# Graph attention with a pre-norm on 8 cores: the head's transfers and weight products in another order, with x as one transfer on ScalarE's queue

## The chip, the cores and the metric

One Trainium2 chip, all 8 cores, each with 512 of the 4096 rows of x and all of the weights, keys and values. The metric is the time of one execution in microseconds of device time, on the slowest core. TensorE (PE) multiplies, VectorE (DVE), ScalarE (ACT) and GpSimd (POOL) compute elementwise, and SyncE (SP) issues transfers; 16 DMA engines per core move the data.

## What is computed

```python
h = maximum(layernorm(x), 0)                  # (4096, 512), eps 1e-5
q = h @ Wq.T + bq;  k = key @ Wk.T + bk;  v = value @ Wv.T + bv
scores = (q @ k.T) / 64 * adj                 # (4096, 4096)
scores = where(abs(scores) < 1e-5, -1e9, scores)
out = x + (softmax(scores) @ v) @ Wm.T + bm
```

The kernel never forms k or v. It folds Wk into q (the "Wk product": q Wk, which is then multiplied by the raw keys) and Wm into Wv (the "M product", Wv and Wm multiplied into one 512x512 matrix, applied at the very end).

## The kernel before

Everything is float32. A fast product of float32 data is made of three matmuls in the format fp32r: each operand is divided into a high part (`weight_to_hi`, `piece_to_hi`: ScalarE copies it into fp32r) and a low part (`weight_to_lo`, `piece_to_lo`: VectorE subtracts the high part from the original), and `three` multiplies high by high, high by low, low by high. This is called split below. An unsplit product is one float32 matmul, for which nothing has to be prepared, but which takes TensorE longer and appears in the trace as two records.

A weight matrix is cut into four slices of 128 rows, k = 0 to 3. The head (all before the scores) runs on TensorE in this order, written out by hand:
- `m_product(k)`: slices 0, 1, 2 of Wv and Wm, unsplit (L256 for slice 0, L262 for 1 and 2), into banks 4 to 7 of PSUM;
- L281: 16 transposes of the normed x, a quarter of x (128 rows) at a time;
- `m_product(3)`, split (L243, `solo<-parts`);
- the Wq product, 48 matmuls (L243, `duo<-hq`), and the Wk product, 48 matmuls (L243, `solo<-turned`) into banks 4 to 7, with one matmul for the row term c between (L306).

Then 16 pairs of key blocks (the scores), 16 pairs of value blocks, and the final product with M. Banks 4 to 7 are free for Wk only once M has been copied out of them, by ScalarE and VectorE, into `m_parts`. VectorE writes the statistics of x (`bn`, L552 and L553), ScalarE the square root (L456), VectorE four small steps, and then each of them norms two quarters of x (L567, L459).

The order of the transfers is SP's instruction order: slice 0 of Wm and Wv in three transfers (`opening`, twice, and `opening_rest`), the first quarter of x, slice 1 of Wm and Wv, the other three quarters of x, all further slices one by one, 256 KB each, then the stream of keys and values. Each has its own semaphore. ScalarE takes up its weights in the order of the table WEIGHT_SPLITS: slice 3 of Wm and Wv, Wq, and Wk; `ORDER` gives TensorE the count for which it waits.

Of the kernel before, what the change touches and what calls it, by code (L numbers as in the profile page):

```python
# [27 lines left out]
UNSPLIT = 3  # L28
OPENING = 768
# [7 lines left out]
WEIGHT_SPLITS = [(i, k) for k in range(UNSPLIT, KC) for i in (WM, WV)] + [(i, k) for i in (WQ, WK) for k in range(KC)]  # L37
# [13 lines left out]
def build(nc, x, opening, opening_rest, weights, stream, adj_chunks, vecs_in, bm, out):  # L51
    with ExitStack() as ctx:
# [33 lines left out]
        head_in = [[sem(f"head_in{i}_{k}") for k in range(KC)] for i in range(4)]  # L86
        opening_in = [sem(f"opening_in{n}") for n in range(3)]
        x_in = [sem(f"x_in{t}") for t in range(T)]
# [4 lines left out]
        ident_zero, ident_ready, ones_ready, eps_ready, pool_set = (  # L93
            sem(s) for s in ("ident_zero", "ident_ready", "ones_ready", "eps_ready", "pool_set"))
# [4 lines left out]
        m_ready, m_hi, m_lo = sem("m_ready"), sem("m_hi"), sem("m_lo")  # L99
# [24 lines left out]

        def raw_weight(i, k):


            return scores[:, PAIRS + (2 * k + i if i in (WM, WV) else 4 * i + k), :]


        first_slices = scores[:, PAIRS:PAIRS + 2, :].rearrange("p a b -> p (a b)")
        first_wm = first_slices[:, 0:OPENING].rearrange("p (h c) -> p h c", h=2)[:, :, 0:D // 2]

        def first_wv(d):
            at = d * OPENING // 2 + D // 2 if d < 2 else OPENING + (d - 2) * P
            return first_slices[:, at:at + P]

        def weight_part(i, part, k):
            slot, at = (0, i) if i in (WM, WV) else ((1 if i == WQ else 3) + k // 2, k % 2)
            return parts[:, slot, part, at * CHUNK:(at + 1) * CHUNK]  # L140
# [37 lines left out]
        with nc.Block() as block:  # L178

            @block.sync  # L180
            def _(sp):
                def load_weight(i, k):
                    sp.dma_start(raw_weight(i, k), weights[bass.ts(KC * i + k, P), :]).then_inc(head_in[i][k], 16)  # L183

                def load_x(t):
                    sp.dma_start(rows[:, 0, t, :], x[bass.ts(t, P), :]).then_inc(x_in[t], 16)  # L186
# [26 lines left out]
                for k in range(2, KC):  # L213
                    load_weight(WM, k)
                    load_weight(WV, k)
                for i in (WQ, WK):
                    for k in range(KC):
                        load_weight(i, k)
# [14 lines left out]
                sp.dma_start(rows[:, 0, :, :], x.rearrange("(t p) d -> p t d", p=P)).then_inc(x_again, 16)  # L233
# [6 lines left out]
            def _(pe):  # L240
# [6 lines left out]
                def m_product(k):  # L247
                    for d in range(KC):
                        cut = slice(d * P, (d + 1) * P)
                        if k == 0:  # L250
                            if d != 1:
                                pe.wait_ge(opening_in[min(d, 2)], 16)
                            for h in range(2):
                                if d == 0 and h == 1:
                                    pe.wait_ge(opening_in[1], 16)
                                nc.tensor.matmul(bank(4 + d)[:, h * D // 2:(h + 1) * D // 2], first_wv(d), first_wm[:, h, :],  # L256
                                                 start=h == 0, stop=False)
                        elif k < UNSPLIT:
                            if d == 0:
                                pe.wait_ge(head_in[WM][k], 16)  # L260
                                pe.wait_ge(head_in[WV][k], 16)
                            nc.tensor.matmul(bank(4 + d), raw_weight(WV, k)[:, cut], raw_weight(WM, k), start=False, stop=False)  # L262
                        else:
# [20 lines left out]
                m_product(KC - 1)  # L284

                for k in range(KC):
# [3 lines left out]
                    for o in range(KC):  # L290
# [4 lines left out]
                        if k == KC - 1:  # L295
                            last.then_inc(q_ready, 1)

# [102 lines left out]
            def _(act):  # L400
                def weight_to_hi(i, k):
                    act.wait_ge(head_in[i][k], 16)
                    nc.scalar.activation(weight_part(i, 0, k), raw_weight(i, k), ACT.Copy).then_inc(weight_hi, 1)
# [57 lines left out]
                for k in range(UNSPLIT, KC):  # L461
                    weight_to_hi(WM, k)
                    weight_to_hi(WV, k)
# [7 lines left out]
                for d in range(KC):  # L471
                    act.wait_ge(m_ready, d + 1)
                    nc.scalar.activation(m_parts[:, d, 0, :], bank(4 + d), ACT.Copy).then_inc(m_hi, 1)
# [3 lines left out]
                piece_to_hi(1)  # L477
                act.wait_ge(vecs_here, 16)
                for o in range(KC):
                    act.wait_ge(q_ready, o + 1)  # L480
                    nc.scalar.activation(turned[:, o, 0, :], bank(o), ACT.Identity, bias=vecs[:, 0, o:o + 1]).then_inc(q_hi, 1)
                piece_to_hi(2)
# [66 lines left out]

# [303 lines left out]
```

## Time and profile before

| | us |
|---|---|
| median of 3 runs | 238.7 (238.52 to 239.7) |
| the profiled execution | 238.33 |
| its span on the slowest core (7) | 236.6 |
| spans of the other cores | 235.6 to 236.4 |
| PE busy / DVE / ACT | 228.8 / 193.0 / 137.4 |

The profile is of one execution on its slowest core. "Busy" is the time in which at least one instruction of the engine runs. In the rows below, a time is counted from the first instruction of the span; "idle before <-releaser" is the time in which the engine stood still ahead of an instruction, and what ended it. A group "x12" holds twelve records, and its length reaches from the first start to the last end. The chain of waits goes back from the last instruction to whatever released each step.

### The profile page before, as it was taken

The numbers are of one execution on the slowest core, as the hardware profiler recorded it, in microseconds if no ns is written. First come the engines' busy times: TensorE is split into PE (matmuls) and PEld (weight loads), VectorE is DVE, ScalarE is ACT, GpSimd is POOL, SyncE is SP. The second block draws the span as 40 slices with busy tenths as digits, with TensorE's granted clock in tenths as the row PEclk, the third lists the DMA queues.
The fourth block names the chain that finished last, engine by engine and source line by source line (L and its number), as shares of the span: only waits on it lengthen the run. The fifth ranks groups of instructions, "written<-read, shape, count | busy, mean of one in ns | idle before, by whom it ended". The sixth has DMA issues, their size and how long they took to land.

```text
span 236.6 us, 2732 instructions; the slowest of 8 cores (235.6 to 236.6 us)
## 1 busy us (share of the span) xinstructions
PE 228.8 (97%) x1008; PEld 185.9 (79%) x1008; DVE 193.0 (82%) x208; ACT 137.4 (58%) x153; POOL 1.8 (1%) x10
## 2 busy tenths in 40 slices
PE   4998999999999999999999999999999999999994
PEld 3656887888888888888888888888888878888884
DVE  0449979665989888889886969999997999997952
ACT  2069765628767777667699979757219854001300
POOL 3000000000000000000000000000000000000000
PEclk9999999999999999999999999999999999999999
DMA  5999992265756657493740222224322630000022
GB/s 148 304 310 322 221 320 108 90 155 150 226 152 208 183 175 226 137 265 98 241 166 22 91 90 89 89 91 152 116 93 86 163 106 0 0 0 0 3 89 89
DMA packets 10333, 32.95 MB, mean 139 GB/s; under 512 B 1232, under 2 KB 1872, under 8 KB 9296
## 3 DMA queue, kind: packets, MB, share of 16 engines
q1 hardware_dynamic: 10320, 32.78, 45.3%
q8 instruction: 8, 0.13, 0.2%
q14 instruction: 5, 0.04, 0.1%
HBM read 31.73 MB, written 1.05 MB: 139 GB/s over the span
## 4 chain that ended last, share of the span: by engine, by line
PE 84%; DVE 5%; DMA 3%; ACT 2%; issue 2%; SPq 1%; DVEq 0%; ACTq 0%
PE duo L243 53%; PE solo L243 30%; DMA rows<-x 3%; DVE parts L540 2%; DVE scores L658 2%; ACT rows L459 1%; SPq L186 1%; ACT L456 1%; DVE hq L540 1%; ACT hq L450 0%; DVE sums L673 0%; PE duo L306 0%; SPq L183 0%; DVE solo L684 0%; SPq L205 0%
## 5 line engine op out<-in xcount | busy, mean ns | idle before, releaser
L243 PE MATMUL duo<-hq,parts 128*128 128x512 f32 x480 | 112.3, 390 | 0.0
L243 PEld LDWEIGHTS duo<-hq,parts 128*128 128x128 f32 x480 | 90.0, 188 | 18.6
L243 PE MATMUL solo<-turned,parts 128*128 128x512 f32 x192 | 46.8, 392 | 0.0
L243 PEld LDWEIGHTS solo<-turned,parts 128*128 128x128 f32 x192 | 36.0, 188 | 8.1 <-issue 0.7
L540 DVE TENSOR_TENSOR parts<-raw,parts 128x1024 fp32r<-128x1024 f32 x32 | 38.9, 1217 | 0.0
L243 PE MATMUL solo<-hq,parts 128*128 128x512 f32 x144 | 35.6, 392 | 0.3 <-DVE solo L684 0.3
L423 ACT ACTIVATE parts<-raw 128x1024 fp32r<-128x1024 f32 x32 | 33.4, 1049 | 0.9 <-DMA raw<-stream 0.9
L243 PEld LDWEIGHTS solo<-hq,parts 128*128 128x128 f32 x144 | 26.8, 188 | 6.2 <-DVE solo L684 0.7
L624 DVE TENSOR_TENSOR scores<-duo,rows 128x1024 f32<-128x1024 f32 x16 | 19.6, 1224 | 11.6 <-PE duo L243 11.4
L428 ACT ACTIVATE duo<-row_bc 128x1024 f32<-128x1024 f32 x16 | 16.4, 1027 | 21.6 <-DVE scores L624 21.6
L440 ACT ACTIVATE scores<-scores 128x1024 f32<-128x1024 f32 x16 | 16.9, 1056 | 13.3 <-DVE scores L658 13.2
L639 DVE TENSOR_TENSOR lowest<-lowest,scores 128x1024 f32<-128x1024 f32 x16 | 19.5, 1221 | 0.3
L673 DVE TENSOR_TENSOR sums<-sums,scores 128x1024 f32<-128x1024 f32 x14 | 17.1, 1222 | 0.9
L630 DVE SCALAR_TENSOR_TENSOR scores<-scores 128x1024 f32<-128x1024 f32 x13 | 15.8, 1216 | 0.0
L436 ACT ACTIVATE scores<-scores,steep_bias 128x1024 f32<-128x1024 f32 x13 | 15.0, 1154 | 0.4
L434 ACT ACTIVATE scores<-scores 128x1024 f32<-128x1024 f32 x13 | 13.6, 1046 | 0.0
L243 PE MATMUL duo<-turned,parts 128*128 128x512 f32 x48 | 13.3, 389 | 0.0
L540 DVE TENSOR_TENSOR hq<-scores,hq 128x1024 fp32r<-128x1024 f32 x8 | 9.7, 1218 | 3.4 <-ACT hq L450 3.4
L658 DVE TENSOR_TENSOR scores<-scores,solo 128x1024 f32<-128x1024 f32 x10 | 12.1, 1213 | 0.2 <-PE solo L334 0.2
L528 ACT ACTIVATE turned<-solo 128x512 fp32r<-128x512 f32 x3 | 1.8, 599 | 18.1 <-PE solo L243 18.1
L540 DVE TENSOR_TENSOR turned<-scores,turned 128x1024 fp32r<-128x1024 f32 x8 | 9.7, 1218 | 1.9 <-ACT turned L450 1.9
L243 PEld LDWEIGHTS duo<-turned,parts 128*128 128x128 f32 x48 | 9.0, 188 | 1.9
(98 smaller groups left out, 167.8 us busy)
## 6 DMA issues: line engine op xcount, KB each, us to landing
raw<-stream SPq DMA_DIRECT2D x32, 512.0 KB, 3.7
rows<-adj_chunks SPq DMA_DIRECT2D x8, 1024.0 KB, 6.8
scores<-weights SPq DMA_DIRECT2D x14, 256.0 KB, 8.1
rows<-x SPq DMA_DIRECT2D x4, 256.0 KB, 6.7
rows<-x SPq DMA_DIRECT2D x1, 1024.0 KB, 8.2
out<-rows SPq DMA_DIRECT2D x3, 256.0 KB, 2.1
scores<-opening SPq DMA_DIRECT2D x2, 192.0 KB, 2.6
out_bias<-bm SPq DMA_DIRECT2D x1, 256.0 KB, 15.0
```

The lines of the kernel that those rows point to most:

```text
L243: last = nc.tensor.matmul(to, w(a), m(b), start=start and n == 0, stop=stop and n == len(PARTS) - 1, skip_group_check=seeds)
L423: nc.scalar.activation(piece_part(s, 0), raw[:, s % RAW, :], ACT.Copy).then_inc(piece_hi, 1)
L428: nc.scalar.activation(duo[g % 2][:, :, :], both(row_bc[:, :]), ACT.Copy).then_inc(seeded, 1)
L434: nc.scalar.activation(steep_of(g), pair_of(g), ACT.Abs).then_inc(abs_done, 1)
L436: nc.scalar.activation(steep_of(g), steep_of(g), ACT.Relu, bias=steep_bias[:, :], scale=-STEEP).then_inc(steep, 1)
L440: nc.scalar.activation(pair_of(g), pair_of(g), ACT.Exp, scale=-1.0 / SCORE_DIV).then_inc(exped, 1)
L540: nc.vector.tensor_tensor(to, x, dt_hi.bitcast(F32), ALU.subtract).then_inc(lo_sem, 1)
L624: nc.vector.tensor_tensor(pair_of(g), duo[g % 2][:, :, :], rows[:, c % 2, 2 * (g % 2):2 * (g % 2) + 2, :], ALU.mult).then_inc(scored, 1)
L630: nc.vector.scalar_tensor_tensor(out=pair_of(g), in0=steep_of(g), scalar=PENALTY, in1=pair_of(g), op0=ALU.min, op1=ALU.subtract).then_inc( ...
L639: nc.vector.tensor_tensor(lowest[:, :, :], lowest[:, :, :], pair_of(g), ALU.min).then_inc(low_done, 1)
L658: nc.vector.tensor_tensor(pair_of(g), pair_of(g), both(bank(4 if first else 1)), ALU.subtract).then_inc(shifted, 1)
L673: nc.vector.tensor_tensor(sums[:, :, :], pair_of(0) if g == 1 else sums[:, :, :], pair_of(g), ALU.add).then_inc(summed, 1)
```

## The change

The transfers of the head are cut and ordered anew. Slice 0 comes in two transfers, of 192 and 320 KB. The slices of Wm and Wv with equal k lie side by side in memory and come as one transfer of 512 KB, and so do two slices each of Wq and of Wk. ScalarE issues two of them on its own queue: slice 1, and then the whole x as one transfer of 1 MB whose rows are 8 KB long per partition, with one semaphore. SP waits until slice 1 has landed before it issues the rest, in the order slice 2, Wq, slice 3, Wk.

Slices 1 and 2 are split as slice 3 is, in a slot of their own for slice 1; slices 2 and 3 share one, so that slice 3's high part waits for the product of slice 2 (`m_used`). TensorE's order is now slices 0 and 1, transposes, slice 2, Wq, slice 3, Wk. The copies of M into `m_parts` stand behind those of q on ScalarE and VectorE. ScalarE's first function is a square root of one column. GpSimd sets the constant that it reads ahead of the other constants.

```diff
-WEIGHT_SPLITS = [(i, k) for k in range(UNSPLIT, KC) for i in (WM, WV)] + [(i, k) for i in (WQ, WK) for k in range(KC)]
+WEIGHT_SPLITS = [(i, k) for k in (1, 2) for i in (WM, WV)] + [(WQ, k) for k in range(KC)]
+WEIGHT_SPLITS += [(i, 3) for i in (WM, WV)] + [(WK, k) for k in range(KC)]
@@ SP
-                for n in range(2):
-                    sp.dma_start(first_slices[:, n * OPENING // 2:(n + 1) * OPENING // 2],
-                                 opening[bass.ts(n, P), :]).then_inc(opening_in[n], 16)
-                sp.dma_start(first_slices[:, OPENING:2 * D], opening_rest).then_inc(opening_in[2], 16)
-                load_x(0)
-                load_weight(WM, 1)
-                load_weight(WV, 1)
-                for t in range(1, T):
-                    load_x(t)
...
+                sp.dma_start(home_of(0)[:, 0:OPENING], opening).then_inc(opening_in, 16)
+                sp.dma_start(home_of(0)[:, OPENING:2 * D], opening_rest).then_inc(head_in[0], 16)
+
+                sp.wait_ge(head_in[1], 16)
+                load_weights(2)
+                load_weights(head_piece(WQ, 0))
+                load_weights(head_piece(WQ, 2))
+                load_weights(3)
+                load_weights(head_piece(WK, 0))
+                load_weights(head_piece(WK, 2))
@@ TensorE
-                for k in range(KC - 1):
-                    m_product(k)
+                m_product(0)
+                m_product(1)
...
-                m_product(KC - 1)
+
+                m_product(2)
...
+                m_product(3)
@@ ScalarE
+                act.wait_ge(eps_ready, 1)
+                nc.scalar.activation(std[:, 0:1], eps_bias[:, :], ACT.Sqrt).then_inc(root_there, 1)
+                act.dma_start(home_of(1), weights[0:P, :]).then_inc(head_in[1], 16)
+                act.dma_start(rows[:, 0, :, :].rearrange("p t d -> p (t d)"), x).then_inc(x_in, 16)
                 act.wait_ge(ones_ready, 1)
                 nc.scalar.activation(ones_hi[:, :], ones[:, :], ACT.Copy).then_inc(ones_split, 1)
-                act.wait_ge(eps_ready, 1)
+                weight_to_hi(WM, 1)
+                weight_to_hi(WV, 1)
+                act.wait_ge(root_there, 1)
@@ VectorE
+                weight_to_lo(WM, 1)
+                weight_to_lo(WV, 1)
                 for t in range(T):
-                    dve.wait_ge(x_in[t], 16)
+                    if t == 0:
+                        dve.wait_ge(x_in, 16)
                     link(nc.vector.bn_stats(bn[:, t, :], rows[:, 0, t, :]))
```

TensorE's instructions from its start to the product that follows the transposes; `duo` and `solo` are banks of PSUM, `scores` is where raw weights lie, `parts` the split ones. Before:

```order
L256 MATMUL solo<-scores 128x256 x8
L262 MATMUL solo<-scores 128x512 x8
L281 MATMUL duo<-ident,rows 128x128 x16
L243 MATMUL solo<-parts 128x512 x12
L243 MATMUL duo<-hq,parts 128x512 x48
L243 MATMUL solo<-turned,parts 128x512 x24
```

And now:

```order
L257 MATMUL solo<-scores 128x256 x8
L243 MATMUL solo<-parts 128x512 x12
L279 MATMUL duo<-ident,rows 128x128 x16
L243 MATMUL solo<-parts 128x512 x12
L243 MATMUL duo<-hq,parts 128x512 x48
L243 MATMUL solo<-parts 128x512 x12
L243 MATMUL solo<-turned,parts 128x512 x24
```

One product of a slice is gone from ahead of the transposes, and two stand behind them where one stood.

ScalarE's instructions from its start to the splits behind the normed rows, with the semaphores that each waits for. Before:

```order
L453 ACT_TABLE_LOAD
L453 ACTIVATE ones_hi<-ones 128x128 [waits ones_ready]
L456 ACT_TABLE_LOAD [waits var_ready]
L456 ACTIVATE std<-mean_var,eps_bias 128x4 [waits eps_ready]
L459 ACTIVATE rows<-rows,newton,rstd 128x512 [waits rstd_ready]
L459 ACTIVATE rows<-rows,newton,rstd 128x512
L403 ACTIVATE parts<-scores 128x512 [waits head_in0_3]
L403 ACTIVATE parts<-scores 128x512 [waits head_in1_3]
```

And now:

```order
L460 ACT_TABLE_LOAD
L460 ACTIVATE std<-eps_bias 128x1 [waits eps_ready]
L461 DMA scores<-weights 128x1024
L462 DMA rows<-x 128x2048
L464 ACTIVATE ones_hi<-ones 128x128 [waits ones_ready]
L409 ACTIVATE parts<-scores 128x512 [waits head_in1] x2
L469 ACTIVATE std<-mean_var,eps_bias 128x4 [waits var_ready,root_there]
L472 ACTIVATE rows<-rows,newton,rstd 128x512 [waits rstd_ready]
L472 ACTIVATE rows<-rows,newton,rstd 128x512
L409 ACTIVATE parts<-scores 128x512 [waits head_in2] x2
```

The table load ahead of the second square root is gone, two transfers and two splits have come in ahead of it.

VectorE's first instructions. Before:

```order
L552 BN_STATS bn<-rows 128x6 [waits x_in0]
L553 BN_AGGR mean_var<-bn 128x2 [waits dve_step]
L552 BN_STATS bn<-rows 128x6 [waits x_in1]
L553 BN_AGGR mean_var<-bn 128x2 [waits dve_step]
L552 BN_STATS bn<-rows 128x6 [waits x_in2]
L553 BN_AGGR mean_var<-bn 128x2 [waits dve_step]
L552 BN_STATS bn<-rows 128x6 [waits x_in3]
```

And now:

```order
L554 TENSOR_TENSOR parts<-scores,parts 128x512 [waits weight_hi] x2
L569 BN_STATS bn<-rows 128x6 [waits x_in]
L570 BN_AGGR mean_var<-bn 128x2 [waits dve_step]
L569 BN_STATS bn<-rows 128x6
L570 BN_AGGR mean_var<-bn 128x2 [waits dve_step]
```

Four waits for quarters of x have become one for the whole of it, and the low parts of slice 1 are made ahead of it.

## Rows read from the trace of the kernel before

**Rows 1.** What PE waited for in the whole trace: total us, times, longest.
```profile
PE solo L256 <- DMA scores<-opening: 3.5, 1, 3.5
PE solo L243 <- DVE parts L540: 0.9, 1, 0.9
PE solo L243 <- DVE solo L684: 0.3, 1, 0.3
```

**Rows 2.** PE in order of time: start us, us, instruction, [idle before <-releaser].
```profile
3.48 5.86 PE L256 MATMUL solo<-scores 128*128 128x256 f32 x16 [3.48 <-DMA scores<-opening]
9.18 7.40 PE L262 MATMUL solo<-scores 128*128 128x512 f32 x16
16.42 1.91 PE L281 MATMUL duo<-ident,rows 128*128 128x128 f32 x16
19.21 3.01 PE L243 MATMUL solo<-parts 128*128 128x512 f32 x12 [0.88 <-DVE parts L540]
22.05 11.04 PE L243 MATMUL duo<-hq,parts 128*128 128x512 f32 x48
...
38.48 1.02 PE L306 MATMUL duo<-row_bc,ones 128*128 128x512 f32 x2
```

**Rows 3.** The chain of waits of the head: start us, us, what.
```profile
4.46 7.59 DMA rows<-x
...
12.07 0.70 DVE bn L552
...
13.07 1.28 ACT L456
...
14.36 0.31 ACT std L456
...
15.70 1.52 ACT rows L459 x2
```

**Rows 4.** Issues of transfers by SP in order of time.
```profile
0.74 0.85 SPq L205 DMA_DIRECT2D scores<-opening  x2
...
3.52 1.38 SPq L186 DMA_DIRECT2D rows<-x  x3
```

**Rows 5.** Stretches: length, busy us (instructions) by engine, PEclk, DMA share, GB/s.
```profile
2.00:5.00 3.00, 1.51 (x4) 1.25 (x5) 0.00 (x0) 0.33 (x2) 0.56 (x1) 1.00 0.76 195
5.00:12.05 7.05, 7.05 (x21) 4.71 (x20) 2.51 (x6) 0.00 (x0) 0.00 (x0) 1.00 0.97 305
...
6.00:7.00 1.00, 1.00 (x3) 0.80 (x3) 0.00 (x0) 0.00 (x0) 0.00 (x0) 1.00 1.05 326
...
8.00:9.00 1.00, 1.00 (x7) 0.84 (x5) 0.05 (x1) 0.00 (x0) 0.00 (x0) 1.00 1.00 297
```

**Rows 6.** Single transfers later on: size, us from issue to landing.
```profile
rows<-adj_chunks SPq DMA_DIRECT2D x1, 1024.0 KB, 6.1
...
raw<-stream SPq DMA_DIRECT2D x1, 512.0 KB, 3.6
```

**Rows 7.** DVE in order of time: the statistics of x.
```profile
10.15 0.69 DVE L552 BATCH_NORM_STATS2 bn<-rows 128x6 f32<-128x512 f32 x1 [2.10 <-DMA rows<-x]
...
10.98 0.66 DVE L552 BATCH_NORM_STATS2 bn<-rows 128x6 f32<-128x512 f32 x1
...
12.80 0.18 DVE L553 BATCH_NORM_AGGREGATE mean_var<-bn 128x2 f32<-128x6 f32 x1
```

**Rows 8.** DVE in order of time: m_parts, q, the c row.
```profile
24.02 2.47 DVE L540 TENSOR_TENSOR m_parts<-solo,m_parts 128x512 fp32r<-128x512 f32 x4
...
31.88 2.73 DVE L592 SCALAR_TENSOR_TENSOR turned<-duo,vecs,turned 128x512 fp32r<-128x512 f32 x4 [1.64 <-ACT turned L481]
...
35.36 2.32 DVE L596 SCALAR_TENSOR_TENSOR row_bc<-duo,vecs,row_bc 128x512 f32<-128x512 f32 x3
```

**Rows 9.** ScalarE in order of time: m_parts and q.
```profile
22.16 2.06 ACT L473 ACTIVATE m_parts<-solo 128x512 fp32r<-128x512 f32 x4
...
31.16 2.67 ACT L481 ACTIVATE turned<-duo,vecs 128x512 fp32r<-128x512 f32 x4 [2.96 <-PE duo L243]
```

More of the change, by code:

```diff
@@ L27 @@
 WM, WV, WQ, WK = range(4)
-UNSPLIT = 3
-OPENING = 768
+OPENING = 384
+HEAD = 2 * KC
 RAW = 4
@@ L181, in _, with load_weights @@
             def _(sp):
[L182 to L186, printed above, removed]
+                def load_weights(n):
+                    sp.dma_start(home_of(n), weights[bass.ts(n - 1, P), :]).then_inc(head_in[n], 16)
                 def load_piece(s):
@@ L470, in _ @@
                 weight_to_hi(WQ, 3)
-                for d in range(KC):
-                    act.wait_ge(m_ready, d + 1)
-                    nc.scalar.activation(m_parts[:, d, 0, :], bank(4 + d), ACT.Copy).then_inc(m_hi, 1)
+                weight_to_hi(WM, 3)
+                weight_to_hi(WV, 3)
                 for k in range(KC):
@@ L481, in _ @@
                     nc.scalar.activation(turned[:, o, 0, :], bank(o), ACT.Identity, bias=vecs[:, 0, o:o + 1]).then_inc(q_hi, 1)
+                for d in range(KC):
+                    act.wait_ge(m_ready, d + 1)
+                    nc.scalar.activation(m_parts[:, d, 0, :], bank(4 + d), ACT.Copy).then_inc(m_hi, 1)
+                piece_to_hi(1)
                 piece_to_hi(2)
@@ L580, in _ @@
                 weight_to_lo(WQ, 3)
-                for d in range(KC):
-                    dve.wait_ge(m_hi, d + 1)
-                    less_hi(m_parts[:, d, 1, :], m_lo, bank(4 + d), m_parts[:, d, 0, :])
+                weight_to_lo(WM, 3)
+                weight_to_lo(WV, 3)
                 for k in range(KC):
@@ L593, in _ @@
                                                    in1=turned[:, o, 0, :].bitcast(F32), op0=ALU.add, op1=ALU.subtract).then_inc(q_lo, 1)
+                for d in range(KC):
+                    dve.wait_ge(m_hi, d + 1)
+                    less_hi(m_parts[:, d, 1, :], m_lo, bank(4 + d), m_parts[:, d, 0, :])
                 link(nc.vector.tensor_scalar(row_bc[:, :], bank(0), vecs[:, 1, 0:1], bq_bk[:, :], ALU.mult, ALU.add))
@@ L833 @@
     stream = np.concatenate([keys, values], axis=0)
-    weights = np.concatenate([np.asarray(L0_gnn_Wm).T, np.asarray(L0_gnn_Wv), np.asarray(L0_gnn_Wq).T, np.asarray(L0_gnn_Wk)], axis=0)
+    slices = lambda a: np.asarray(a).reshape(-1, P, D)
+    beside = lambda blocks: np.concatenate([np.concatenate(two, axis=1) for two in zip(blocks[0::2], blocks[1::2])], axis=0)
+    wm, wv = slices(np.asarray(L0_gnn_Wm).T), slices(L0_gnn_Wv)
+    weights = beside([s for k in range(1, KC) for s in (wm[k], wv[k])] + list(slices(np.asarray(L0_gnn_Wq).T)) + list(slices(L0_gnn_Wk)))
     vecs = np.stack([np.asarray(v).reshape(KC, P).T for v in (L0_gnn_bq, L0_gnn_bk, L0_gnn_bv)], axis=1).reshape(P, 3 * KC)
-    wm, wv = weights[0:P], weights[D:D + P]
-    opening = np.concatenate([np.concatenate([wm[:, 0:D // 2], wv[:, 0:P]], axis=1),
-                              np.concatenate([wm[:, D // 2:], wv[:, P:2 * P]], axis=1)], axis=0)
+    opening = np.concatenate([wm[0][:, 0:D // 2], wv[0][:, 0:P]], axis=1)
+    opening_rest = np.concatenate([wm[0][:, D // 2:], wv[0][:, P:]], axis=1)
     x, adj = np.asarray(x), np.asarray(adj)
```

70 lines of the change are left out of this document (33 added, 37 removed).

## The prediction

> **What bounds the kernel now.** I read the waits of PE first: in the whole trace TensorE stands idle before only three instructions, 3.5 us for the first transfer, 0.9 us for DVE in the head, 0.3 us late [rows 1]. So whatever delays PE in the head delays the end by as much, and only the head can be changed. Next, PE in order of time: product k = 0 of Wv and Wm from 3.48, k = 1 and 2 (unsplit) from 9.18, transposes of the normed x from 16.42, product k = 3 (split) from 19.21, Wq from 22.05 [rows 2]. PE looks full, but the 0.88 us of idle time ahead of 19.21 says that at this point it was the follower. The chain of waits shows the leader: the last quarter of x lands at 12.05 (4.46 + 7.59), then its statistics, a table load of 1.28 us, the square root, the factors, ScalarE's two normed blocks until 17.22, and the split of slice 3, for which PE waits [rows 3]. The k = 0 to 2 products are cover below this chain. The path is: x lands (12.05), 7.16 us later product k = 3 starts (19.21), and everything behind it is PE at full occupation.
>
> **The changed chain.** Call X the moment at which x has landed.
> 1. Statistics. Now each quarter of x is counted as it comes and only the last stands behind the landing: 12.07 to 12.98, 0.91 us [rows 3, 7]. With one semaphore for 1 MB all four stand behind it. Two neighbours start 10.98 - 10.15 = 0.83 us apart [rows 7]: 3 x 0.83 = +2.49 us.
> 2. Table load. The square root is now the first function of ScalarE, and no load stands between the statistics and it: 14.36 - 13.07 = -1.29 us [rows 3]. The Trainium skill, ScalarE: Activation LUTs, section "What ACT_TABLE_LOAD costs", gives a switch 1.28 us and a drain of 1.38 us besides. The row shows the square root starting 0.01 us after the load, on an engine that was empty, so I count the row; by the page the sum would be 1.4 us lower.
> 3. From the square root to the first product behind it nothing changes: 19.21 - 14.36 = 4.85 us. So that product starts at X + 0.02 + 3.40 + 0.09 + 4.85 = X + 8.36.
> 4. The moved slice. Before the change three of four slices are multiplied ahead of the chain's end, where they cost nothing; after it only two. Behind it stand k = 2 and k = 3, each 22.05 - 19.21 = 2.84 us [rows 2], so one more: +2.84 us. That slices 1 and 2 are split (12 matmuls, 2.84 us, for 4 in 3.7 us, half of 7.40) saves PE 1.7 us in all, but the saving on slice 1 falls into idle time, and that on slice 2 is inside the 2.84.
>
> Together: change = (X - 12.05) + 2.49 - 1.29 + 2.84 = X - 8.0.
>
> **When x lands.** Ahead of its end stand 192 + 320 + 512 + 1024 = 2048 KB, 2.10 MB, just as many as before. The DMA engines moved 195 GB/s from 2 to 5 us (0.585 MB) and 305 from 5 to 12.05, at 0.97 busy share [rows 5]. The remaining 1.51 MB at 305 take 4.96 us: 9.96. That x3 landed at 12.05 instead is because bytes of later transfers were moved among its own. After the change SP holds the later weights back until slice 1 has landed: its last byte (1.05 MB) at 6.5, landed at about 7.2 (estimate). A transfer of 512 KB takes 3.6 us and one of 1024 KB 6.1 [rows 6], so 1.1 us go by before bytes flow: SP's next slices share the engines from about 8.3. At a third to a half of 305 GB/s for 2.7 us that is 0.27 to 0.41 MB; I take 0.35 MB, 1.15 us more: X = 11.1. That x is issued at about 1 to 2.5 us and not at 4.46 as the last part was [rows 3, 4] gives nothing: the engines were busy. The rule for this is in the Trainium skill, DMA: Bandwidth & Descriptors, section "Issuing engines are not separate DMA queues": transfers issued on several engines interleave on the same 16 engines, and only issue time is saved. The busy share of 0.97 agrees. Another table there, "Rules for kernel authors", wants 1 MiB per transfer for most bandwidth, which would speak for an early X (rival 2).
> Ends: all bytes at 305 GB/s from 2.0 on, with nothing of SP's among them, X = 8.9; the landing of before plus SP's share at the high end (0.25 MB, 0.8 us), X = 12.9. What speaks for the middle is that the slow stretch from 2 to 5 is the start-up of the same first transfers, and the hold by SP is real but ends before x does.
>
> **Sum:** 11.1 - 8.0 = +3.1 us. The profiled execution took 238.33 us (span 236.6), so 241.4; the median of three is 238.7, 0.37 above it, and what I predict is a median: 241.8. The ends of X give +0.9 (239.6) and +4.9 (243.6).
>
> **What I cost at nothing, and its cover.** PE's second matmul waits for 320 KB instead of 192, perhaps until 5.3; then seven of eight matmuls (5.86 us for eight) until about 10.5 and k = 1 until 13.3, while the transposes can't start before X + 5.3 = 16.4. This cover is 3 us thick. The split of slice 1 on ScalarE and DVE lies ahead of x's landing. SP's wait stops six weight transfers and all behind them: slice 2 lands soon after x, Wq (1.05 MB more) at about 15, the rest of the weights by about 20.5 at 305 GB/s; ScalarE asks for them at X + 6.3 = 17.4, 18.6, and from 22 on. m_parts: copied by ScalarE in 2.06 us and by DVE in 2.47 [rows 8, 9]; now behind the q blocks. With E the end of Wq (22.05 + 11.04 = 33.1 before), DVE ends q at E + 1.5 and the m blocks at E + 2.1 to 4.1, wanted at E + 2.84 to 4.97: 0.7 us of cover. The c row on DVE (0.80 + 2.32 us) ends at E + 7.3, wanted at 38.48 - 33.1 + 2.84 = E + 8.2 [rows 2, 8]. The end of the kernel has no slack that would take up 3 us, as rows 1 say.
>
> **Rivals.**
> 1. The clock falls. Up to 7 or 8 us PE starts 3 records a us, and 7 in 8 to 9 [rows 5]: the 256-column matmuls ran at the lower level (1.2 GHz) for the 4.2 us after an idle start of 3.48 us, then at 2.4, though the granted clock reads 1.00. After the change PE idles from 13.3 to 16.4, has 1.91 us of transposes spread over a stretch, and idles again until X + 8.36 = 19.5. For it: 3.1 us is near 3.48, and the slowest of eight cores counts. Against: 0.88 us of idling did nothing, and no row shows a fall in mid-run. Price: 4.2 us at half speed loses 2.1, total +5.2: 243.9. The Trainium skill, TensorE: Matmul & The Clock Gate, Part 1, says that the throttled state is the default to which an idle array returns; that speaks for this rival.
> 2. x arrives as fast as the rows allow, X below 9.2, because the early bytes aren't slow with larger rows and SP's slices come late: +0.9 us, 239.6. No measurable change.
> 3. m_parts comes late: if ScalarE or DVE fall more than 0.7 us behind at the turn from Wq to Wk, PE waits there again. Some +0.5 us more: 242.3.
> 4. Faster: PE becomes the bound. If x landed so early that the chain never leads, PE would run 9.18 + 2.84 + 1.91 = 13.9 and start k = 2 there: 13.9 + 2.84 - 19.21 = -2.4 us, 236.3. The gain passes 0.5% from X = 6.8 down. For it: two issuing queues, everything issued 2 us sooner. Against: 2.10 MB from 2.0 to 6.8 are 437 GB/s, where 305 were moved.
>
> **Chances.** Forecast 0.56, clock 0.20, early x 0.12, late m_parts 0.06, faster 0.06. About 0.5% (1.2 us) is what a measurement of this kernel can tell from none. Faster 0.06, same 0.12, slower 0.82. The range: from the early x (239.5) to most of the clock's case (243.9 and a late X on top): 244.8.
>
> **What would show it.** DVE's first statistics start at X, near 11 and 3.4 us before the square root; no table load at the square root; PE idle about 3 us ahead of the transposes, some 1.3 us more ahead of k = 2 at X + 8.4; then no wait until the scores. A clock that fell shows as 128x512 matmuls at twice their spacing behind 19 us. Wrong if DVE's statistics start before 9, or if the product k = 2 is not the one that waits.

## The result, and the profile after it

The changed kernel took 241.94 us (median of six runs, 241.51 to 242.81), the kernel before, run beside it on the same chip, 239.58 (six runs, 238.52 to 240.26). The ratio is 1.011, with an interval from 1.008 to 1.014: slower by 2.4 us between the medians, and by 2.0 to 3.4 by the interval. The prediction said 241.8, and slower.

The profiled execution took 241.51 us, its span on core 5 is 239.7; before they were 238.33 and 236.6, so the two profiled spans stand 3.1 us apart. The rows are of core 5 unless another is named.

What PE waited for in the changed kernel (total us, times, longest), beside [rows 1]:

```profile
PE solo L257 <- DMA scores<-opening: 4.3, 1, 4.3
PE solo L257 <- DMA scores<-opening_rest: 3.0, 1, 3.0
PE solo L243 <- DVE parts L554: 1.0, 1, 1.0
```

The second, 3.0 us for the rest of slice 0, was not foreseen in that size; before there was no such wait. After the head PE waits only for the same 0.3 us as before (the last of [rows 1]); so what the head loses is lost at the end. PE in order of time, beside [rows 2] (start us, us, instruction, idle before it and what ended that):

```profile
4.29 1.22 PE L257 MATMUL solo<-scores 128*128 128x256 f32 x2 [4.29 <-DMA scores<-opening]
8.51 5.50 PE L257 MATMUL solo<-scores 128*128 128x256 f32 x14 [2.99 <-DMA scores<-opening_rest]
13.65 3.12 PE L243 MATMUL solo<-parts 128*128 128x512 f32 x12
17.05 1.94 PE L279 MATMUL duo<-ident,rows 128*128 128x128 f32 x16 [0.28 <-DVE rows L584]
19.99 2.99 PE L243 MATMUL solo<-parts 128*128 128x512 f32 x12 [1.01 <-DVE parts L554]
22.82 11.04 PE L243 MATMUL duo<-hq,parts 128*128 128x512 f32 x48
33.70 2.88 PE L243 MATMUL solo<-parts 128*128 128x512 f32 x12
36.42 5.60 PE L243 MATMUL solo<-turned,parts 128*128 128x512 f32 x24
41.86 1.02 PE L307 MATMUL duo<-row_bc,ones 128*128 128x512 f32 x2
```

Only two slices (17 us and earlier) stand ahead of the transposes. Behind them come k = 2, Wq, k = 3 and Wk without a gap, and the matmul for the row term c starts at 41.86 where it started at 38.48: 3.38 us later, in a span that is 3.1 longer. The chain of waits, beside [rows 3]:

```profile
1.29 10.44 DMA rows<-x
...
11.76 0.70 DVE bn L569
...
14.86 0.19 DVE mean_var L570
...
15.15 0.31 ACT std L469
...
16.48 1.52 ACT rows L472 x2
```

Four statistics now follow the landing (11.76 to 15.05), no table load stands between them and the square root (15.15), and from there on the steps are as long as they were. The transfers (queue, count, size, us from issue to landing) and the point at which SP goes on after its wait, beside [rows 4, 6]:

```profile
rows<-x ACTq DMA_DIRECT2D x1, 1024.0 KB, 10.4
...
scores<-weights ACTq DMA_DIRECT2D x1, 512.0 KB, 5.7
scores<-opening_rest SPq DMA_DIRECT2D x1, 320.0 KB, 7.3
...
scores<-opening SPq DMA_DIRECT2D x1, 192.0 KB, 3.5
```

```profile
6.57 4.60 SPq L191 DMA_DIRECT2D scores<-weights  x6
```

The 320 KB that PE needs second were issued at 1.17 and took 7.3 us, more than the 512 KB beside them on ScalarE's queue (5.7). They landed at 8.5, 1.9 us after slice 1, which PE needs only behind them. And what the DMA engines moved in two stretches (length, busy us of PE, PEld, DVE, ACT and POOL, PEclk, DMA share, GB/s), beside [rows 5]:

```profile
2.00:5.00 3.00, 0.71 (x2) 0.50 (x2) 0.00 (x0) 0.43 (x3) 0.56 (x1) 1.00 0.90 185
5.00:11.00 6.00, 3.01 (x8) 2.04 (x7) 1.29 (x2) 1.15 (x2) 0.00 (x0) 1.00 1.02 287
```

The cores differ in when x lands. Call X the start of a core's first statistics:

```profile
core 2: 238.6 us, clock 1.000
...
core 5: 239.7 us, clock 1.000
```

```profile
10.66 0.69 DVE L569 BATCH_NORM_STATS2 bn<-rows 128x6 f32<-128x512 f32 x1 [3.06 <-DMA rows<-x]
```

Core 5 has X = 11.76 and a span of 239.7, core 2 X = 10.66 and 238.6. On all eight cores span minus X lies between 227.86 and 227.94 us. That is the path of the forecast, measured eight times: whatever moves X moves the end by as much.

One thing is needed to read what follows: in some runs pairs of cores had a mean granted clock of about 0.88 (spans near 260 us), for four of the kernels below in every run and for a reason that I don't know, so these cores are left out throughout and the spans of the others compared.

### The profile page after: what moved, and what is told of

Its sections match the earlier page's. It is cut to its first block, busy times and chain, and to the rows that moved or that the text cites. A ratio compares the mean times of both kernels' runs of the same rounds, so it can differ in the third digit from the quotient of the medians.

```text
span 239.7 us, 2751 instructions; the slowest of 8 cores (238.6 to 239.7 us)
## 1 busy us (share of the span) xinstructions
PE 228.1 (95%) x1016; PEld 187.6 (78%) x1016; DVE 195.5 (82%) x212; ACT 138.7 (58%) x157; POOL 1.8 (1%) x10
## 4 chain that ended last, share of the span: by engine, by line
PE 84%; DVE 6%; DMA 4%; issue 2%; ACT 2%; DVEq 0%; ACTq 0%
PE duo L243 52%; PE solo L243 31%; DMA rows<-x 4%; DVE parts L554 2%; DVE scores L676 2%; DVE bn L569 1%; ACT rows L472 1%; DVE hq L554 0%; ACT hq L456 0%; DVE sums L691 0%; PE duo L307 0%; DVE solo L702 0%; DVE mean_var L570 0%; ACT parts L409 0%; ACT L460 0%
## 5 line engine op out<-in xcount | busy, mean ns | idle before, releaser
L642 DVE TENSOR_TENSOR scores<-duo,rows 128x1024 f32<-128x1024 f32 x16 | 19.6, 1223 | 11.6 <-PE duo L243 11.4
L446 ACT ACTIVATE scores<-scores 128x1024 f32<-128x1024 f32 x16 | 16.9, 1056 | 13.3 <-DVE scores L676 13.2
L554 DVE TENSOR_TENSOR parts<-scores,parts 128x512 fp32r<-128x512 f32 x14 | 8.8, 686 | 8.4 <-ACT parts L409 8.4
L257 PE MATMUL solo<-scores 128*128 128x256 f32 x16 | 6.7, 593 | 7.3 <-DMA scores<-opening 4.3
L243 PE MATMUL duo<-turned,parts 128*128 128x512 f32 x48 | 13.3, 389 | 0.0
L676 DVE TENSOR_TENSOR scores<-scores,solo 128x1024 f32<-128x1024 f32 x10 | 12.1, 1214 | 0.2 <-PE solo L335 0.2
```

The source lines that it names most:

```text
L243: last = nc.tensor.matmul(to, w(a), m(b), start=start and n == 0, stop=stop and n == len(PARTS) - 1, skip_group_check=seeds)
L446: nc.scalar.activation(pair_of(g), pair_of(g), ACT.Exp, scale=-1.0 / SCORE_DIV).then_inc(exped, 1)
L554: nc.vector.tensor_tensor(to, x, dt_hi.bitcast(F32), ALU.subtract).then_inc(lo_sem, 1)
L642: nc.vector.tensor_tensor(pair_of(g), duo[g % 2][:, :, :], rows[:, c % 2, 2 * (g % 2):2 * (g % 2) + 2, :], ALU.mult).then_inc(scored, 1)
L676: nc.vector.tensor_tensor(pair_of(g), pair_of(g), both(bank(4 if first else 1)), ALU.subtract).then_inc(shifted, 1)
```

## The experiments

"Mean span" is the mean over the cores that held a granted clock of 0.998 or more, over all runs of that kernel, with their number in brackets, beside the same of the kernel before on that chip. Numbers of cores, such as 24 of 30, are counted over all runs too. By this measure the change itself costs 239.48 [45] - 236.66 [54] = 2.82 us; the second number is of the chip of the next experiment, as the spans of the kernel before that ran beside the change are not on record. The kernel before had 236.13 to 236.66 on the four chips of the experiments, so a difference of such means is good to some 0.5 us when it is set beside that of another chip. Span minus X, read within one profiled run, does not have this spread. X is the mean over the eight cores of the profiled run (11.29 for the change, 10.66 to 11.78).

### Everything on one queue

Slice 1 and x are issued by SP, in the order slice 0, slice 1, x, then the wait and the other weights.

```diff
                 sp.dma_start(home_of(0)[:, OPENING:2 * D], opening_rest).then_inc(head_in[0], 16)
+                load_weights(1)
+                sp.dma_start(rows[:, 0, :, :].rearrange("p t d -> p (t d)"), x).then_inc(x_in, 16)
                 sp.wait_ge(head_in[1], 16)
...
-                act.dma_start(home_of(1), weights[0:P, :]).then_inc(head_in[1], 16)
-                act.dma_start(rows[:, 0, :, :].rearrange("p t d -> p (t d)"), x).then_inc(x_in, 16)
```

> The changed kernel with slice 1 and x issued by SP behind slice 0, so that one queue carries everything; same bytes, same order. Theory (the chain from x's landing sets the end): the rest of slice 0 lands near 5.3 us instead of 8.5, TensorE ends its second slice near 13 instead of 16.8, but x lands at 11.7 within 0.6 as before and the product behind the transposes starts 8.3 us later, so the span stays at 239.7 within 0.7 and the time at 241.9. Rival (the two queues starve slice 0, and TensorE's late start is what was lost): 2.5 to 3 us faster, about 239.2.

Measured: the rest of slice 0 now landed at 4.2 to 6.2 us on the eight cores, where it had landed at 6.7 to 8.5. Mean span 239.47 [6] against 236.66 [54], +2.81: as slow as the change. X 11.64, span minus X 227.85 to 227.93 on the cores that kept their clock. So the late slice 0 costs nothing in the end, and neither does the second queue: the rival that put the loss on slice 0 falls. (These are the few cores that kept their clock; the constant span minus X says the same without a mean.)

But only few cores stayed at full clock. Spans and mean granted clock of three of the eight in the profiled run:

```profile
core 1: 241.0 us, clock 0.986
...
core 3: 239.6 us, clock 1.000
...
core 7: 241.2 us, clock 0.986
```

PE on core 1, then on core 3 (columns as above), each with its row of the stretch from 16.9 to 24.5 us:

```profile
16.89 3.64 PE L281 MATMUL duo<-ident,rows 128*128 128x128 f32 x16 [3.29 <-DVE rows L584]
20.19 4.12 PE L245 MATMUL solo<-parts 128*128 128x512 f32 x12
```

```profile
16.90:24.50 7.60, 7.60 (x30) 6.76 (x31) 6.13 (x11) 6.21 (x13) 0.00 (x0) 0.63 0.97 304
```

```profile
16.96 1.94 PE L281 MATMUL duo<-ident,rows 128*128 128x128 f32 x16 [3.05 <-DVE rows L584]
19.91 2.97 PE L245 MATMUL solo<-parts 128*128 128x512 f32 x12 [1.01 <-DVE parts L554]
```

```profile
16.90:24.50 7.60, 6.53 (x36) 5.59 (x37) 6.25 (x11) 7.59 (x15) 0.00 (x0) 1.00 0.99 296
```

With slice 0 early, PE was through with slice 1 early too and stood idle for 3.29 us ahead of the transposes. On core 1 the granted clock of the stretch behind is 0.63, and 0.50 in its first 3.1 us, the lower of the two levels (1.2 and 2.4 GHz); the transposes took 3.64 us for 1.94 and the split product 4.12 for 2.97. Core 3 idled for 3.05 and kept 1.00. The cores that idled for 3.17, 3.29, 3.37, 3.60 and 4.38 us fell (1, 2, 4, 6, 7), those with 2.08, 2.90 and 3.05 did not (0, 3, 5). Over all runs 24 of 30 cores fell: 12 with a mean clock near 0.99 had 240.22, 12 near 0.985 had 241.28, so a fall costs 0.75 or 1.8 us. This is the forecast's first rival. In the changed kernel only 3 of 48 cores had such a fall (0.991 to 0.993, spans 240.1 to 241.0); the late slice 0 cuts the idling there in two (3.0 and 0.28 us on core 5).

### The idling filled

The same with fourteen matmuls of 128 columns, on the block of ones, between slice 1 and the transposes; they are work of no use.

```diff
                 m_product(1)
+                pe.wait_ge(ones_ready, 1)
+                for n in range(14):
+                    nc.tensor.matmul(bank(0)[:, 0:P], ones[:, :], ones[:, :], start=True, stop=True)
                 pe.wait_ge(ident_ready, 1)
```

> The one-queue kernel with 14 extra 128-column matmuls of a constant (3 us of work that the reference doesn't need) between slice 1 and the transposes, where TensorE stood still for 2 to 4 us. Theory (that idling is what lowers the clock, and costs 0.7 to 1.8 us): no core shows a granted clock between 0.98 and 0.995, the transposes take 1.94 us on every core instead of up to 3.65, and all such cores have spans of 239.0 to 239.9. Rival (the clock falls for another reason): half of the cores still at 0.986 to 0.993 and 240 to 241.7.

PE of core 5:

```profile
13.32 3.29 PE L276 MATMUL duo<-ones 128*128 128x128 f32 x28
16.68 1.94 PE L284 MATMUL duo<-ident,rows 128*128 128x128 f32 x16
```

Measured: 13 of the 14 cores counted held 1.00, one had 0.993. Mean span 239.58 [13] against 236.21 [66]. In the profiled run, none of whose cores is among the 14, the transposes still took 1.91 to 1.94 us on six cores; on the two others (2.3 us) the mean clock of the whole run was 0.82. So it was the idling that lowered the clock; the work put into it buys back only what the fall cost, and the head is no shorter.

### Slice 2 back ahead of the transposes

On one queue again. The product k = 2 is made unsplit ahead of the transposes, as in the kernel before, with its slice transferred right behind the wait; k = 3 is split and made between the transposes and Wq (the two omissions in the diff); the splits on ScalarE and DVE are renumbered to match. The copies of M stay where the change put them, behind those of q.

```diff
                 m_product(1)
+                m_product(2)
                 pe.wait_ge(ident_ready, 1)
...
-                m_product(2)
+                m_product(3)
...
-                m_product(3)
```

> The one-queue kernel with slice 2 unsplit and ahead of the transposes, slice 3 split between the transposes and Wq, as the kernel before has it. Theory (a slice moved behind the chain costs its whole product): 2.6 to 2.8 us less than the one-queue kernel, 239.2. Rival (TensorE has as much to do in either order, and slice 2 lands at 13.7, so its product pushes the transposes back): 0 to 1 us less.

PE of core 4:

```profile
13.61 3.70 PE L263 MATMUL solo<-scores 128*128 128x512 f32 x8 [0.64 <-DMA scores<-weights]
...
20.59 2.97 PE L244 MATMUL solo<-parts 128*128 128x512 f32 x12 [1.01 <-DVE parts L554]
...
36.69 5.71 PE L244 MATMUL solo<-turned,parts 128*128 128x512 f32 x24 [2.25 <-DVE m_parts L554]
```

Measured: mean span 239.81 [10], ratio 1.020 (1.016 to 1.023). Missed (2.6 to 2.8 us less were expected, and it is no faster than the one-queue kernel): slice 2 is out of the way of the chain, but Wk's product now waits 2.25 us for m_parts. Product k = 3 ends before Wq starts and not after it, so Wk's product follows Wq's directly, while the copies of M still stand behind those of q. And the clock fell on 16 of 26 cores (their mean span 241.31). In the profiled run the fall follows that wait on four cores (on core 6 the 24 matmuls behind it took 7.31 us instead of 5.71), while the other four waited the same 2.25 us and kept their clock. I had moved one half of a pair. The two belong together: k = 3 behind Wq is what gives the late copies their cover.

The same, with the copies of M back ahead of the splits of Wk, on ScalarE as shown and on DVE likewise:

```diff
                 weight_to_hi(WQ, 3)
+                for d in range(KC):
+                    act.wait_ge(m_ready, d + 1)
+                    nc.scalar.activation(m_parts[:, d, 0, :], bank(4 + d), ACT.Copy).then_inc(m_hi, 1)
...
-                for d in range(KC):
-                    act.wait_ge(m_ready, d + 1)
-                    nc.scalar.activation(m_parts[:, d, 0, :], bank(4 + d), ACT.Copy).then_inc(m_hi, 1)
```

> The one-queue kernel with slice 2 ahead of the transposes, and with the copies of M back ahead of the split of Wk. Theory (in the first attempt the gain of the moved slice was lost because the copies of M stood behind q, and TensorE waited 2.25 us for them): that wait is gone, the product of Wk starts where Wq ends, and the span falls from 239.8 by 2.3 to 237.5 where x lands at the same time. Rival (the wait was for q and not for M): it stays, 239.8.

PE of core 1:

```profile
13.94 3.70 PE L263 MATMUL solo<-scores 128*128 128x512 f32 x8
...
20.45 2.98 PE L244 MATMUL solo<-parts 128*128 128x512 f32 x12 [1.01 <-DVE parts L554]
...
34.15 5.66 PE L244 MATMUL solo<-turned,parts 128*128 128x512 f32 x24
```

Measured: the wait is gone, and so is the fall of the clock on all but 2 of 44 cores. Mean span 236.92 [42] against 236.21 [66], +0.71, ratio 1.0035 (1.0019 to 1.0051). So the moved slice is worth 2.81 - 0.71 = 2.1 us of the loss, each taken against its own runs of before on its own chip. Span minus X gives 2.3: it is 225.6 in the mean over the cores (225.3 to 226.4) for 227.9. It is less than the 2.84 of the forecast in part because PE takes the lead on some cores: slice 2 lands at 13.0 to 14.8, and where it lands late its product ends behind the chain. Where the chain led (225.3) the difference to 227.9 is 2.6.

### One slice later in the kernel before

The opposite edit, in the kernel before: k = 2, still unsplit, is moved behind the transposes and nothing else.

```diff
-                for k in range(KC - 1):
+                for k in range(KC - 2):
                     m_product(k)
...
+                m_product(KC - 2)
                 m_product(KC - 1)
```

> The kernel before with one line moved: the unsplit product of slice 2 behind the transposes instead of ahead of them. Theory (a product that is moved from ahead of the chain's end to behind it costs its whole length): slice 3 used to start at 19.2; now slice 2 ends at 22.0 there and Wq starts at 24.8 instead of 22.1, +2.8 us on the span of 236.2 to 236.6, so 239.2. TensorE also stands still from 12.9 to 16.1; where the clock falls for that, another 1 to 1.6 us on the core, told by its granted clock below 1. Rival (TensorE has as much to do in either order): no change.

PE of core 4:

```profile
15.99 1.94 PE L281 MATMUL duo<-ident,rows 128*128 128x128 f32 x16 [2.77 <-DVE rows L568]
17.77 3.60 PE L262 MATMUL solo<-scores 128*128 128x512 f32 x8
20.80 3.31 PE L243 MATMUL solo<-parts 128*128 128x512 f32 x12
```

Measured: mean span 238.1 [5] against 236.21, +1.9. In place of 2.8: the unsplit product takes 3.0 us from its start to the next one's, but part of it came to lie in the time that PE had spent waiting for the split of slice 3 (0.88 us on core 7), which hides that part. From the start of the last statistics to Wq 12.1 us went by, 9.98 before: +2.1. In the changed kernel the product behind the transposes is itself the split one and PE still waits 1.01 us ahead of it, so there nothing is hidden. Three of its eight cores counted had a clock of 0.99 and a mean span of 240.27, the two of them in the profiled run after idling 3.55 and 2.81 us ahead of the transposes, where a core with 2.77 kept its clock.

### x in four transfers

With both queues as in the change, ScalarE issues four transfers of 256 KB, each with its semaphore.

```diff
-                act.dma_start(rows[:, 0, :, :].rearrange("p t d -> p (t d)"), x).then_inc(x_in, 16)
+                for t in range(T):
+                    act.dma_start(rows[:, 0, t, :], x[:, t * D:(t + 1) * D]).then_inc(x_in[t], 16)
...
-                    if t == 0:
-                        dve.wait_ge(x_in, 16)
+                    dve.wait_ge(x_in[t], 16)
```

> The changed kernel (two queues) with x in four transfers on ScalarE's queue, a semaphore each. Theory: the statistics again end 2.4 us sooner, but here TensorE's second slice ends at 16.8 and the transposes can't start sooner, so the product behind them starts at 18.7 instead of 20.0: 1.3 us less, 240.6. If TensorE's late start costs nothing here either, 2.4 us less.

The first and the last statistics on core 1 (DVE), and ScalarE's own issues (the start, the time they took, what):

```profile
11.47 0.69 DVE L569 BATCH_NORM_STATS2 bn<-rows 128x6 f32<-128x512 f32 x1 [3.47 <-DMA rows<-x]
...
14.31 0.69 DVE L569 BATCH_NORM_STATS2 bn<-rows 128x6 f32<-128x512 f32 x1 [0.34 <-DMA rows<-x]
```

```profile
1.29 0.93 ACTq L463 DMA_DIRECT2D rows<-x  x2
...
2.25 3.15 ACTq L463 DMA_DIRECT2D rows<-x  x2
```

Measured: mean span 239.26 [32] against 236.66, +2.60; ratio 1.011 (1.008 to 1.014). A gain of 0.2 us in place of 1.3 or 2.4. Four semaphores help only if the quarters land one after the other and the last no later than the whole did. On core 1 the last landed at 14.3, where the 1 MB of the change had landed at 10.9; on core 3 the first came at 8.5 and the last at 12.5. The last quarter landed at 12.2 to 14.3 on the eight cores, the whole x of the change at 10.6 to 11.8. The issues also held ScalarE: the last two took 3.15 us on core 1, 3.22 on core 6 and 1.10 to 1.45 on the others.

The same four transfers on the single queue:

```diff
-                sp.dma_start(rows[:, 0, :, :].rearrange("p t d -> p (t d)"), x).then_inc(x_in, 16)
+                for t in range(T):
+                    sp.dma_start(rows[:, 0, t, :], x[:, t * D:(t + 1) * D]).then_inc(x_in[t], 16)
```

> The one-queue kernel with x in four transfers of 256 KB with a semaphore each. Theory (three of four statistics stand behind the landing because there is one semaphore): the statistics end 0.9 us behind the landing instead of 3.3, and the span falls by 2.4 us if x lands at the same time, 239.5. Rival (x lands later in four parts, with rows of 2 KB instead of 8): the gain is eaten, 0 to 1 us less.

Measured: 239.07 [3] against 236.66, and 239.51 [11] where the clock had dipped to 0.99; first statistics at 9.7 to 11.4, the last at 13.3 to 14.5. Some 0.4 to 0.7 us gained, where 2.4 were expected. So the +2.4 us of the single semaphore can't be had back by splitting the transfer with x at this place in the order; in the kernel before the quarters had come with weights between them.

### SP's wait

Taken away, SP's other weights are issued at once; put on x instead of slice 1, they come only when x is there.

```diff
-                sp.wait_ge(head_in[1], 16)
```

> The changed kernel without SP's wait for slice 1: SP's six transfers of weights are issued at once. Theory (x shares the engines with whatever SP has in flight): SP's bytes flow from about 2.7 us instead of 8, x gets a third to a half of the rate from the start and lands 2 to 4 us later, and the time grows by as much: 244 to 246. Rival (the hold does nothing, since transfers are served in the order of issue): no change, 241.9.

```diff
-                sp.wait_ge(head_in[1], 16)
+                sp.wait_ge(x_in, 16)
```

> The changed kernel with SP waiting for x instead of slice 1. Theory: x has the engines to itself and lands 0.8 to 1.3 us sooner, near 10.6; the weights land some 3 us later, slice 2 near 15, still ahead of ScalarE's need at X + 6.3, Wq near 18.5, at the point of need. Time 240.8 if the cover holds. Rival (the weights become late): the waits for Wq or slice 3 give it back, 241.9 or more.

Measured without the wait: X 12.88, 1.6 us later, less than the 2 to 4 expected; mean span 240.73 [19] against 236.13, +4.60; ratio 1.022 (1.020 to 1.024); span minus X 227.92 to 227.94 on the cores that kept their clock. Measured with the longer wait: X 10.82, 0.47 us earlier, less than the 0.8 to 1.3 expected; mean span 238.89 [32] against 236.13, +2.76; ratio 1.013 (1.011 to 1.015). So, by one profiled run each, the wait that the change adds is worth 1.6 us to it, and what SP's transfers still take from x behind it is 0.5 us. On five cores span minus X is 227.9 again, so there the end came with X. On the three others PE led: 228.3 twice, and 228.6 on core 3, where the rest of slice 0 landed at 11.2 (span 240.0). On the other seven it landed at 7.1 to 8.2, as in the change, and the longer wait only takes transfers away from beside it, so this one late landing is not shown to come from the edit. Whether the half microsecond reaches the mean span isn't shown either: +2.76 beside +2.82 is within the spread between chips.

```profile
3.12 1.22 PE L257 MATMUL solo<-scores 128*128 128x256 f32 x2 [3.12 <-DMA scores<-opening]
11.21 4.80 PE L257 MATMUL solo<-scores 128*128 128x256 f32 x14 [6.86 <-DMA scores<-opening_rest]
```

### The table load put back

The early square root is replaced by a copy, so that the load stands behind the statistics again.

```diff
-                nc.scalar.activation(std[:, 0:1], eps_bias[:, :], ACT.Sqrt).then_inc(root_there, 1)
+                nc.scalar.activation(std[:, 0:1], eps_bias[:, :], ACT.Copy).then_inc(root_there, 1)
```

> The changed kernel with a copy as ScalarE's first function instead of the square root, so that the table load is back behind the statistics. Theory: +1.3 us, 243.2, by the row of 1.28 us. Rival (the switch costs a drain besides, 2.7 us in all): 244.6. Rival (the load is hidden): 241.9.

ScalarE on core 5:

```profile
14.60 1.28 ACT L469 ACT_TABLE_LOAD   x1 [7.04 <-DVE mean_var L570]
15.90 0.30 ACT L469 ACTIVATE std<-mean_var,eps_bias 128x4 f32<-128x4 f32 x1
```

Measured: 240.89 [15] against 236.13, ratio 1.024 (1.018 to 1.029), span minus X 229.15 to 229.37: 1.3 us more than the 227.9 of the change. (The means alone, +4.76 for +2.82, would say 1.9; the spread between chips and a later X are in that.) The square root starts 0.02 us after the load. The Trainium skill, ScalarE: Activation LUTs, section "What ACT_TABLE_LOAD costs", adds a drain of 1.38 us to the 1.28 of a switch; on this engine, which had stood idle for 7 us, only the load is to be seen.

### The one good part alone

The kernel before with the early square root and nothing else (GpSimd writes eps_bias first for it), and the same with six matmuls on the block of ones ahead of slice 0 (of no use to the result, 1.03 to 3.96 us).

```diff
+                act.wait_ge(eps_ready, 1)
+                nc.scalar.activation(std[:, 0:1], eps_bias[:, :], ACT.Sqrt).then_inc(root_there, 1)
                 act.wait_ge(ones_ready, 1)
                 nc.scalar.activation(ones_hi[:, :], ones[:, :], ACT.Copy).then_inc(ones_split, 1)
-                act.wait_ge(eps_ready, 1)
+                act.wait_ge(root_there, 1)
```

> The kernel before with one edit: a square root of one column as ScalarE's first function, so that no table is loaded behind the statistics. Theory: the chain is 1.29 us shorter, but TensorE ends its third slice at 16.4 and the transposes at 18.3, so slice 3 starts at 18.3 instead of 19.2: 0.9 us less than the kernel before. Rival (the chain alone counts): 1.3 less. Rival (the clock or the weights give it back): 0.

```diff
+                pe.wait_ge(ones_ready, 1)
+                for n in range(6):
+                    nc.tensor.matmul(bank(0)[:, 0:P], ones[:, :], ones[:, :], start=True, stop=True)
                 for k in range(KC - 1):
                     m_product(k)
```

> The kernel above with six extra 128-column matmuls of a constant on TensorE ahead of the first transfer's landing, from about 0.95 to 3.5 us (work that the reference doesn't need). Theory (the first 256-column matmuls run at 1.2 GHz because the engine stood still before): the level rises some 2.5 us sooner, slices 0 to 2 end about 1.3 us sooner, TensorE no longer holds the transposes and the whole table load is gained: 1.3 us less than the kernel before. Rival (the slow start has another cause, such as the transfers): as the kernel above.

PE of core 0 with the early root alone:

```profile
10.44 7.11 PE L262 MATMUL solo<-scores 128*128 128x512 f32 x16 [1.61 <-DMA scores<-weights]
17.38 1.91 PE L281 MATMUL duo<-ident,rows 128*128 128x128 f32 x16
```

Measured: 235.69 [48] against 236.21 [64], -0.52 (ratio 0.999, 0.994 to 1.003), and with the six matmuls 235.62 [45], -0.59 (0.997, 0.992 to 1.002). Expected were 0.9 and 1.3. The load is out of the chain, but of its 1.29 us only half a microsecond reaches the end: PE now waits up to 1.6 us for slice 1 and goes from slice 2 into the transposes without a pause. It has become the bound: the 0.88 us for which PE waited ahead of slice 3 are those of core 7, and the other seven cores of the kernel before waited 0 to 0.5 us there, so only that much could be gained. The six matmuls make slice 0 itself faster (4.8 to 5.2 us; without them 5.2 to 6.4 on seven cores), but they also hold its start to 3.75, where it had begun at 3.1 to 3.65. It ends at 8.5 to 8.9, as it had without them on six of the eight cores (8.3 to 8.8), and PE then waits for slices 1 and 2. Neither is told apart from the kernel before by its ratio; they have the lowest mean spans found, and the change has not.

## Why the prediction was right, and where it wasn't

The sign and the path were right. That the time came out within 0.2 us (241.8 for 241.94) is in part luck, as two sizes made up for each other: I forecast +3.1 us on a median of 238.7; the kernel before came to 239.58 in the runs beside the change, and the change cost 2.4 in medians and 2.8 in mean spans. Step by step:

- **X.** Forecast 11.1, on the profiled core 11.7, mean over the cores 11.29. Near, but its two terms missed against each other. I had x at 10.0 without SP's bytes and 1.15 us for these. With SP held until x was there, X was 10.82, so the first was 0.8 too early (185 and 287 GB/s were moved in place of 195 and 305), and SP's bytes cost 0.5, not 1.15. The Trainium skill, DMA: Bandwidth & Descriptors, section "Issuing engines are not separate DMA queues", says that transfers issued by several engines interleave on the same 16 and that only issue time is saved; one queue or two giving the same time agrees with it.
- **Statistics**, +2.49: 3.29 us for 0.91, +2.38. Right.
- **Table load**, -1.29: 0.11 us from the statistics to the square root for 1.38, and +1.3 when put back. Right.
- **From X to the first product behind the transposes**, X + 8.36: 19.99 - 11.73 = 8.26. Right.
- **The moved slice**, +2.84: k = 2 takes PE from 19.99 to 22.82, 2.83 us, and k = 3 from 33.70 to 36.42, 2.72. Undone it gave back 2.1 to 2.3 in the mean and 2.6 where the chain led. The mechanism is right, and the size is that of a PE that has nothing to wait for.
- **The cover ahead of the transposes**, "3 us thick": this step failed. I had slice 1's product end at 13.3 because the rest of slice 0 would be there "perhaps" at 5.3. It landed at 8.49, the product ended at 16.8, and 0.28 us of cover was left (0 to 1.8 on the other cores). The time was right only because 0.28 is still above nothing.
- **Late m_parts** (rival 3): no wait. DVE copied them in 2.65 us, rows below. The first copy was done at 35.97 and wanted at 36.42: 0.45 us of cover for the 0.7 forecast. The c row ends at 41.02 for a use at 41.86, 0.84 for the 0.9 worked out. That the cover lies in product k = 3, and is thin, is what the run with the slice moved alone showed (2.25 us of waiting).

```profile
35.29 2.65 DVE L554 TENSOR_TENSOR m_parts<-solo,m_parts 128x512 fp32r<-128x512 f32 x4
...
38.69 2.33 DVE L614 SCALAR_TENSOR_TENSOR row_bc<-duo,vecs,row_bc 128x512 f32<-128x512 f32 x3
```

- **The clock** (rival 1): nearly absent from the changed kernel (3 of 48 cores), since the 3.1 us of idling ahead of the transposes were cut short by the late slice 0. The mechanism exists: with slice 0 early it struck 24 of 30 cores, at 0.75 or 1.8 us each, where I had 2.1. The Trainium skill, TensorE: Matmul & The Clock Gate, Part 1, calls the throttled state the one to which an idle array returns, and here the granted clock shows it (0.50 behind 3.29 us of idling). It also struck where X came later and PE idled longer: 19 of 38 cores without SP's wait, 15 of 30 with the table load put back. My evidence against it, that no row of the kernel before showed a fall, was worth little: none of its rows had so long an idle time to show.
- **Early x** (rival 2) **and faster** (rival 4): no core of the profiled run had X below 10.66.

The sum of the parts: statistics +2.4, table load -1.3, the moved slice +2.1 to 2.6. That makes 3.2 to 3.7; the 2.8 measured leave 0.4 to 0.9 us to an x that lands earlier. The profiled runs bear this out: before, the last statistics began at 11.87 in the mean over the cores, and X of the change is 11.29 there (11.6 by the spans of all its runs), so x gained 0.3 to 0.6 us. Why the 320 KB came so late beside ScalarE's transfers is not settled: the runs show that it goes with the second queue (4.2 to 6.2 us on one, 6.7 to 8.5 on two), not what in the DMA engines does it.

## What to carry to other kernels

Find the step that waits last and measure span minus the moment of its release on every core: where this is a constant, each later edit can be priced by what it moves that moment. Work that lies ahead of such a point is free and costs its full length behind it, and a single semaphore for a transfer puts everything counted by it behind the landing; check both before merging transfers. Move a step together with the steps that cover it, and look twice at a wait of two to four microseconds ahead of TensorE, as it may cost its clock besides.

## What the runs showed of the hardware that was not expected

- A transfer issued on SP's queue at 1.17 us beside larger ones on ScalarE's landed after 7.3 us (320 KB; at 6.7 to 8.5 us on the eight cores, and once at 11.2 in another run of the same order); issued first on one queue it landed at 4.2 to 6.2 us.
- TensorE's granted clock fell after idle times of 3.17 us and more in the one-queue kernel and not after 3.05. With the table load put back it fell after 2.36 and 2.86 and not after 1.77; with slice 2 moved alone it fell on four cores of eight after the same 2.25 us (Wk's wait). So the length of the idle time alone doesn't tell the cores that fall from those that don't.
- The last of four transfers of 256 KB landed later than one of 1 MB: at 12.2 to 14.3 us where the single one had landed at 10.6 to 11.8.
- ScalarE's transfers were issued at 0.88 and 1.29 us, beside its table load and not behind it; but the issues of the third and fourth quarter of x held it for 1.1 to 3.2 us.
